# Six buffers in place of four in the ring of raw adjacency pieces

## The edit

The ring `a_raw` has six buffers instead of four. A piece c lies in buffer c % 6, with a load semaphore for each buffer. A load of piece c therefore waits for the split, the stored sum and the mask of piece c - 6 instead of c - 4. The order of the sync queue stays, as do the four slots of the second operand, of the split parts, of the masks, and the four semaphores of stored sums. The row of scores in layer 1 takes the first four buffers.

```diff
--- before.py
+++ after.py
@@ -76,6 +76,7 @@
 MASKS = {0: 0, 1: 1, 4: 2, 10: 3}
 MASK_BLOCK = ((0, 0), (0, 1), (1, 1), (1, 0))
 APART = 10
+RAW_RING = 6
 HOMES = (dict(Z11=2, Z21=1, Z12=5, Z22=4, R12=0, R11=3, R22=2, R21=1),
          dict(Z11=3, Z21=1, Z12=0, Z22=2, R12=5, R11=4, R22=3, R21=1))
 ADDS = (0, 1, 1, 2, 1, 2, 1)
@@ -188,7 +189,7 @@
         with nc.sbuf_tensor("parts", [P, TILES, 2, W], F32R) as parts:
             pass
         wt = sb("wt", [P, NW, N])
-        a_raw = sb("a_raw", [P, Q, KQ * P])
+        a_raw = sb("a_raw", [P, RAW_RING, KQ * P])
         a_hi = sb("a_hi", [P, Q, KQ, P], F32R)
         a_lo = sb("a_lo", [P, Q, KQ, P], F32R)
         xt = sb("xt", [P, 4, HB, D])
@@ -222,7 +223,7 @@
         PS_T, PS_Z2, PS_Z1, PS_Z0 = 4, 5, 6, 7
         PS_TC, PS_G = 5, (6, 7)
         second = xt[:, :, :, :].rearrange("p s b f -> p s (b f)")
-        s_b = [s_b0[:, :], a_raw[:, :, :].rearrange("p q c -> p (q c)")]
+        s_b = [s_b0[:, :], a_raw[:, 0:Q, :].rearrange("p q c -> p (q c)")]
         x1 = [x1_t[:, e] for e in range(2)]
         g = [g0[:, :, :], g1[:, :, :]]
         z_flat = z_st[:, :, :, :].rearrange("p e a w -> p (e a w)")
@@ -261,7 +262,7 @@
         ds_out = sem("ds_out")
         g_out = [sem(f"g_out{e}") for e in range(2)]
 
-        a_in = [sem(f"a_in{q}") for q in range(Q)]
+        a_in = [sem(f"a_in{u}") for u in range(RAW_RING)]
         second_in = [sem(f"second_in{q}") for q in range(Q)]
         sum_ready = sem("sum_ready")
         sum_out = [sem(f"sum_out{q}") for q in range(Q)]
@@ -379,16 +380,17 @@
 
                 n, r = divmod(c, CHUNKS)
                 q = c % Q
-                if c >= Q:
-                    before = c - Q
+                u = c % RAW_RING
+                if c >= RAW_RING:
+                    before = c - RAW_RING
                     sp.wait_ge(split_ready, before + 1)
                     if before // CHUNKS in SUMS:
-                        sp.wait_ge(sum_out[q], slot_uses(SUMS[before // CHUNKS], before) * DMA)
+                        sp.wait_ge(sum_out[before % Q], slot_uses(SUMS[before // CHUNKS], before) * DMA)
                     if before // CHUNKS in MASKS and before // CHUNKS != APART:
                         sp.wait_ge(mask_ready, mask_count(before))
                 if n in STORED:
                     sp.wait_ge(sum_out[q], slot_uses(STORED[n], c) * DMA)
-                    sp.dma_start(a_raw[:, q, :], s_dram[STORED[n], r]).then_inc(a_in[q], DMA)
+                    sp.dma_start(a_raw[:, u, :], s_dram[STORED[n], r]).then_inc(a_in[u], DMA)
                     if n == APART:
                         if r < Q:
                             sp.wait_ge(h_ready, JOBS + TILES)
@@ -397,7 +399,7 @@
                             sp.wait_ge(mask_ready, mask_count(c - Q))
                         sp.dma_start(second[:, q, :], adjacency(MASK_BLOCK[MASKS[n]], r)).then_inc(second_in[q], DMA)
                     return
-                sp.dma_start(a_raw[:, q, :], adjacency(RAW[n], r)).then_inc(a_in[q], DMA)
+                sp.dma_start(a_raw[:, u, :], adjacency(RAW[n], r)).then_inc(a_in[u], DMA)
                 if n not in SUMS:
                     return
                 if n == 2 and r < Q:
@@ -412,7 +414,7 @@
 
                 n, r = divmod(c, CHUNKS)
                 sp.wait_ge(sum_ready, sum_count(c))
-                sp.dma_start(s_dram[SUMS[n], r], a_raw[:, c % Q, :]).then_inc(sum_out[c % Q], DMA)
+                sp.dma_start(s_dram[SUMS[n], r], a_raw[:, c % RAW_RING, :]).then_inc(sum_out[c % Q], DMA)
 
             def turn_mask(c):
 
@@ -552,8 +554,8 @@
                     pool.wait_ge(second_in[q], slot_uses(len(SUMS), c) * DMA)
                     a = second[:, q, :]
                 else:
-                    pool.wait_ge(a_in[q], (c // Q + 1) * DMA)
-                    a = a_raw[:, q, :]
+                    pool.wait_ge(a_in[c % RAW_RING], (c // RAW_RING + 1) * DMA)
+                    a = a_raw[:, c % RAW_RING, :]
                 if uses > 1:
                     pool.wait_ge(mask_turned[q], (uses - 1) * DMA)
                 nc.gpsimd.tensor_scalar(mask[:, q, :], a, 0.0, None, ALU.is_gt).then_inc(mask_ready, 1)
@@ -561,9 +563,9 @@
             def make_sum(c):
 
                 n, q = c // CHUNKS, c % Q
-                pool.wait_ge(a_in[q], (c // Q + 1) * DMA)
+                pool.wait_ge(a_in[c % RAW_RING], (c // RAW_RING + 1) * DMA)
                 pool.wait_ge(second_in[q], slot_uses(SUMS[n], c) * DMA)
-                nc.gpsimd.tensor_tensor(a_raw[:, q, :], a_raw[:, q, :], second[:, q, :],
+                nc.gpsimd.tensor_tensor(a_raw[:, c % RAW_RING, :], a_raw[:, c % RAW_RING, :], second[:, q, :],
                                         ALU.add if n == 5 else ALU.subtract).then_inc(sum_ready, 1)
 
             def close(i):
@@ -662,10 +664,10 @@
                 if n in SUMS:
                     act.wait_ge(sum_ready, sum_count(c))
                 else:
-                    act.wait_ge(a_in[q], (c // Q + 1) * DMA)
+                    act.wait_ge(a_in[c % RAW_RING], (c // RAW_RING + 1) * DMA)
                 if c >= Q:
                     act.wait_ge(chunk_used, c - Q + 1)
-                nc.scalar.activation(a_hi[:, q].rearrange("p k c -> p (k c)"), a_raw[:, q, :],
+                nc.scalar.activation(a_hi[:, q].rearrange("p k c -> p (k c)"), a_raw[:, c % RAW_RING, :],
                                      ACT.Copy).then_inc(hi_ready, 1)
 
             def copy_product(n, m):
@@ -848,7 +850,7 @@
 
                 q = c % Q
                 dve.wait_ge(hi_ready, c + 1)
-                nc.vector.tensor_tensor(a_lo[:, q].rearrange("p k c -> p (k c)"), a_raw[:, q, :],
+                nc.vector.tensor_tensor(a_lo[:, q].rearrange("p k c -> p (k c)"), a_raw[:, c % RAW_RING, :],
                                         a_hi[:, q].rearrange("p k c -> p (k c)").bitcast(F32),
                                         ALU.subtract).then_inc(split_ready, 1)
 
```

## What the kernel has to compute

```python
# layer 0
h = relu(layernorm(x))
x1 = einsum('bnf,nw->bwf', h, adj);  x2 = 2 * einsum('bnf,nw->bwf', x1, adj) - h
x = x + relu(concat([h, x1, x2, x1, x2]) @ Theta1 + bias)
# layer 1
h = relu(layernorm(x)) @ w
e = leaky_relu((h @ a_src)[:, :, None] + (h @ a_dst)[:, None, :], 0.2)
x = x + softmax(where(adj > 0, e, -inf)) @ h
```

## Baseline

| what | value |
|---|---|
| time, median of 3 runs | 1282.42 us (1281.72 to 1282.64) |
| the profiled execution: its time, its span | 1282.1 us, 1280.4 us |
| TensorE matmul busy | 1231.8 us, 96% of the span |
| VectorE, ScalarE, GpSimd busy | 896.2, 465.5, 382.2 us |
| sum on GpSimd (L566) | 64, mean 1431 ns |
| high part on ScalarE (L668), low part on VectorE (L851) | 224 each, mean 630 and 843 ns |
| issue to landing, medians: raw piece from the adjacency, second piece, store of a sum | 3.8, 4.4, 4.9 us |
| the same: raw piece from a stored sum, z tile for closing | 3.5, 4.3 us |

### One profiled run, no edit

One profiled execution on the slowest core, in us unless ns is written; L12 is line 12 of the kernel. 1 busy time (PEld: TensorE's weight loads), 2 busy tenths in 40 slices (PEclk: granted clock), 3 DMA queues, 4 the chain that ended last, 5 costly groups with the idle time before them and its releaser, 6 DMA issues. The chain is left out here.

```text
span 1280.4 us, 21882 instructions
## 1 busy us (share of the span) xinstructions
PE 1231.8 (96%) x8069; PEld 1109.2 (87%) x8069; DVE 896.2 (70%) x1502; ACT 465.5 (36%) x1031; POOL 382.2 (30%) x380
## 2 busy tenths in 40 slices
PE   5999999999988899999999998999999999999997
PEld 4998988888766688888788876999999999999997
DVE  5655567777558734985767877977787777777773
ACT  6778663323222333563336665331101010101101
POOL 4544455546667410325213334320000000000000
PEclk9999999999999999999999999999999999999999
DMA  8999998889998833669858999334040321304011
GB/s 215 239 223 221 232 247 272 277 261 202 265 281 278 266 106 97 206 202 263 196 157 264 332 321 305 100 116 135 1 133 10 122 81 50 125 6 132 0 34 33
DMA packets 216772, 224.28 MB, mean 175 GB/s; under 512 B 79792, under 2 KB 148304, under 8 KB 215664
## 3 DMA queue, kind: packets, MB, share of 16 engines
q1 hardware_dynamic: 204416, 182.04, 50.8%
q0 software_dynamic: 12272, 41.18, 9.1%
HBM read 147.39 MB, written 67.39 MB: 168 GB/s over the span
## 5 line engine op out<-in xcount | busy, mean ns | idle before, releaser
L1218 PE MATMUL ps<-g,wt 128*128 128x129 f32 (+1 forms) x4096 | 466.3, 277 | 3.1 <-DVE blocks L900 3.0
L1218 PEld LDWEIGHTS ps<-g,wt 128*128 128x128 f32 x4096 | 463.5, 193 | 4.8 <-DVE blocks L900 3.3
L1201 PE MATMUL ps<-parts,a_hi 128*128 128x512 f32 x896 | 360.6, 402 | 18.5 <-DVE a_lo L851 11.2
L1203 PE MATMUL ps<-parts,a_lo 128*128 128x512 f32 x896 | 350.8, 391 | 0.0
L1202 PE MATMUL ps<-parts,a_hi 128*128 128x512 f32 x896 | 350.0, 391 | 0.0
L851 DVE TENSOR_TENSOR a_lo<-a_raw,a_hi 128x512 fp32r<-128x512 f32 x224 | 188.4, 843 | 165.4 <-ACT a_hi L668 164.3
L668 ACT ACTIVATE a_hi<-a_raw 128x512 fp32r<-128x512 f32 x224 | 141.1, 630 | 316.5 <-PE ps L1203 171.4
L1201 PEld LDWEIGHTS ps<-parts,a_hi 128*128 128x128 f32 x896 | 169.1, 189 | 59.8 <-DVE a_lo L851 16.0
L1203 PEld LDWEIGHTS ps<-parts,a_lo 128*128 128x128 f32 x896 | 168.9, 188 | 36.5
L1202 PEld LDWEIGHTS ps<-parts,a_hi 128*128 128x128 f32 x896 | 169.5, 189 | 31.9
L988 DVE SCALAR_TENSOR_TENSOR wt<-a_raw,rq,mt 128x2048 f32<-128x2048 f32 x64 | 149.4, 2349 | 42.7 <-PE ps L1218 42.7
(11 more groups left out here) (85 smaller groups left out, 773.0 us busy)
## 6 DMA issues: line engine op xcount, KB each, us to landing
a_raw<-in_adj SPq DMA_DIRECT2D x160, 256.0 KB, 3.8
xt<-in_x SPq DMA_DIRECT2D x64, 256.0 KB, 4.3
z_scratch<-z_st POOLq DMA_DIRECT2D x64, 256.0 KB, 3.9
zin<-z_scratch SPq DMA_DIRECT2D x64, 256.0 KB, 4.3
sum_scratch<-a_raw SPq DMA_DIRECT2D x64, 256.0 KB, 4.9
a_raw<-sum_scratch SPq DMA_DIRECT2D x64, 256.0 KB, 3.5
xt<-in_adj SPq DMA_DIRECT2D x48, 256.0 KB, 4.4
g<-g_scratch SPq DMA_DIRECT2D x8, 1040.0 KB, 8.2
```

The costliest lines, as they stand in the source:

```text
L1201: nc.tensor.matmul(acc(n, m), a_hi[:, q, mm, :], hi, start=k == 0, stop=False)
L1203: last = nc.tensor.matmul(acc(n, m), a_lo[:, q, mm, :], hi, start=False, stop=k == TILES - 1)
L1218: last = nc.tensor.matmul(ps[:, t // PER, col:col + GC], wt[:, u, P * t:P * (t + 1)], g[e][:, jj * NW + u, 0:GC], start=opens, stop=True, ...
```

## Forecast, written ahead of the run

TensorE was taken to bound nearly everywhere except 340 to 440 us; of 20 us lost, some 14 were recoverable, transfers taking a third back, leaving 9.4 us, hence 1273 us, 1267 to 1280 in 8 of 10 cases.

## Timing with the edit

The edit saved 1.5% of the run time.

The kernel with six buffers takes 1264.3 us (median of 4 runs, 1261.95 to 1266.09) against 1282.53 us before on the same chip: a ratio of 0.985, 95% interval 0.983 to 0.987, or 18.2 us. The forecast was 1273 us with a range of 1267 to 1280: the right way, half of the size, and outside the range. The profiled run of after was the longest of its four (1266.09 us), so the two traces show 16.0 us of the 18.2: spans of 1264.4 and 1280.4 us.

The account below looks back on a forecast made before the run.

Parts of the forecast that it names:

- the wait for stored sums: Sync queue, 340 to 440 us: 43.6 us standing for stores of older sums, which should nearly vanish with six slots.
- a turn of a buffer: Ring of raw pieces: load about 4 us, sum 1.43, store 4.9, over 10 us for four pieces TensorE uses in 10.9.
- the rest to other waits, which stay: Last two windows: of 20 us lost, what is not among the some 14 us was put to other waits, unchanged.
- the late pieces: Products 5 and 6: TensorE stands 11.2 us for late split pieces; with the clock after it, some 14 us can return.
- The share given to the transfers: Products 5 and 6 need 338 GB/s, at most 282 shown; transfers take a third of the gain back, leaving 9.4 us.
- The way to slower: Earlier raw loads queue ahead of second operands, closing tiles and stores; sums come later, about 1287 us; slower 0.07.
- Elsewhere TensorE is full already: Outside the stretch from 340 to 440 us, TensorE sets the end, at 2.71 us for a piece of twelve matmuls.

## Afterwards

### Why the forecast had the direction right and half of the size

**The main cause is the wait for stored sums, as forecast.** In products 5 and 6 (two consecutive blocks of work of 16 pieces each, from 340 to 440 us) GpSimd adds a second operand to each raw piece in place, and the sync queue stores the sum. With four buffers, a raw piece could be loaded only when the store of the sum four pieces earlier had landed in DRAM. The sync queue stood 43.6 us for that between 340 and 440 us; with six buffers it stood 2.6 us. With six buffers and that one wait put back, the kernel took 1278.07 us: of the 18.2 us gained, 13.8 were gone. The estimate that a turn of a buffer (load about 4 us, sum 1.43, store 4.9, then issue and queueing) is too long for four pieces of TensorE (10.9 us) held: in the trace of before a turn takes 12.9 us at the median in these products, and five buffers (13.6 us) gave 1264.45 us, as much as six.

The Trainium skill says on its page "Perfetto Trace Analysis", section "Optimization Strategy", that the same gap repeating on the engine that should be saturated can mean that there isn't room for the next tile, and names the buffer count. The trace agrees in part: with more buffers TensorE's waits for a split piece fell from nine, 11.2 us together, to five, 5.0 us, in that stretch; but the nine were of 0.3 to 3.3 us each and not the same gap repeating.

**The step that failed: "the rest to other waits, which stay".** The forecast took 20 us as lost between 360 and 480 us, gave 14 to the late pieces and held the other 6 fixed. The largest part of those was TensorE's stall of 4.5 us for accumulators where product 7 begins (440.8 to 445.3 us, just behind the stretch whose waits the forecast read), with the slow clock after it. That stall was not separate. VectorE works in program order, and the additions that free those accumulators stood behind the splits of two pieces, which were late because their buffers were still waiting for stored sums. The profile named the last link (the additions), not the first. With six buffers the stall is 0.7 us and the clock stays at its full level: 5.5 of the 16.0 us that the two traces show, from a term that the forecast put at nothing. With 5.5 us more its sum would have come to about 1267.5 us, just inside its range. With six buffers and the store wait alone put back, the two pieces at this turn took 11.9 us again, as before, against 6.4. With four buffers and only those additions moved ahead of the two splits, the stall fell to 1.2 us and the kernel to 1277.67 us, against 1284.86 us before on that chip. Putting the store wait back for the first four loads of product 7 alone changed nothing (1265.6 us; the stall stayed at 0.7 us). Put back for all loads it brings the stall back, so it takes the waits ahead of those four: lateness gathered over products 5 and 6.

**The share given to the transfers had the wrong reason.** The forecast let busy transfer engines take a third of 14 us back and so came to 9.4. Products 5 and 6 did gain 9.0 us up to the last piece, but that this is close to 9.4 is luck. The transfers moved 314 GB/s from 360 to 420 us where they had moved 282, and the page of before has a slice at 332 later on (from 704 us), so 282 was no bound. The longest wait that remains isn't theirs: 3.05 us at 391.1 us, where eight additions in a row on VectorE (387.7 to 392.5 us) stand ahead of the split of a piece that ScalarE had copied from 384.4 us on. The same wait, ahead of the same piece and behind the same additions, was 3.30 us with four buffers and 2.96 with six and the store wait put back: so it was in the 11.2 us that the forecast put down to stores, and the store wait hardly moved it. With five buffers it was 1.03 us in the one trace; why is open.

**A second term was left out.** The forecast spoke only of the store wait. With six buffers the wait for VectorE's split moves back by two pieces too: with that wait alone put back, the kernel took 1269.47 us, 5.2 us more than without. The two terms add up to 19.0 us, which covers the 18.2. These two count the gain by wait, the 9.0 and 5.5 us above count it by place; both waits have a share in the turn to product 7. Where in the products most of these 5 us lie stays open, since the profiled run with that wait was its fastest and only 1.6 us longer in the trace than that of six buffers, 1.5 of them at the turn to product 7. An effect of both waits shows at the entry to product 5: the first sum there is ready 4.3 us before TensorE uses the piece with four buffers, 6.0 with six and the store wait put back, 6.9 with six and the split wait put back, 10.2 with six.

**The way to slower did not come.** Earlier raw loads did not hold up second operands on the whole: GpSimd's waits for them between 340 and 440 us fell from 34.8 us (18.1 and 16.7) to 17.4 (8.9 and 8.5). Single loads did take longer from issue to landing (medians over the whole run: raw pieces 4.1 us against 3.8, second operands from the adjacency 5.0 against 4.4), but stores of sums took less (4.3 against 4.9), and the loads were issued early enough. "Elsewhere TensorE is full already" held: from product 8 on the gain moves by no more than 0.5 us.

### What to carry to other kernels

For a ring whose buffer is both filled and drained by transfers, add up one turn (load, work in place, store until landed) and compare it with the number of buffers times the period of the engine that it feeds; if the turn is the longer, one more buffer may be all that is missing; here a turn took 12.9 us, four pieces 10.9 and five 13.6, and a sixth buffer gave nothing over the fifth. Before a wait on another engine is called fixed, read what that engine did just before: if it stood in its own program order behind work that is late for the cause under study, the wait goes with that cause. Size a gain from all waits behind the cause, with the slow clock where the trace shows it behind a stall.

### What the runs showed of the hardware

A stall of TensorE can cost more than its length. After the stall of 4.49 us in the kernel before (TensorE idle from 440.8 to 445.3 us), the granted clock was 0.5 (1.2 GHz of 2.4) for 3.4 us, and the piece begun there took 4.40 us where others take 2.72: 1.7 us on top. It doesn't follow from the length of one stall alone: a stall of 2.64 us at 368.6 us was followed by such a fall, one of 3.30 us at 399.7 us in the same run was not.

VectorE got busier as the waits went, 917.0 us against 896.2. A split takes 0.69 us at the median, but up to 1.80 us beside GpSimd: 53 of the 224 splits take over 1 us with six buffers and 43 with four, and each of these overlaps an operation of GpSimd. These rows of after, in order of time, show how:

```profile
421.31 0.68 DVE L853 TENSOR_TENSOR a_lo<-a_raw,a_hi 128x512 fp32r<-128x512 f32 x1
...
421.58 1.57 POOL L578 TENSOR_TENSOR blocks<-blocks,zin 128x512 f32<-128x512 f32 x1 [0.74 <-DMA zin<-z_scratch]
...
421.92 1.78 DVE L860 TENSOR_TENSOR parts<-blocks,parts 128x512 fp32r<-128x512 f32 x1
```

The first operation on VectorE began ahead of GpSimd's and took 0.68 us; the next, of the same size, began inside it and ended at 423.70, 0.55 us after GpSimd's at 423.15: it took 1.78 us in place of 0.68, as if it had begun its work only when GpSimd was done. So the waiting counts as busy time. The Trainium skill, on its page "SBUF — State Buffer", section "SBUF: two separate sides", calls the port pair that the two engines share "an **exclusive lock**, not a bandwidth split"; these rows agree.
